# Mixture 1: low weight halves on VectorE, joins split anew, narrow spans issued by ScalarE

## What was changed

VectorE, not GpSimd, makes the low halves of experts 4 to 7, both of an expert's pair in its in-order stream after the results of the expert before; those of experts 0 to 3 stay on GpSimd. The results of expert 6 go to raw weight space, so their VectorE operations no longer wait for the indirect DMAs of expert 5. At the end GpSimd joins tiles 9 to 6 (it joined 9 to 4), VectorE first adds the last expert's ten tiles and then joins tiles 5 to 0 (it joined tiles 3 to 0, each right after adding it). Of each reload and store, SyncE issues the 112-row span and ScalarE the 13-row one; SyncE issued both.

```diff
+POOL_CLOSES = 6
...
+        def low_half(e, k):
+
+            return (split_low[k], e + 1) if e < FIRST + 2 else (later_low[k], e - FIRST - 1)
...
+        def result_tiles(e):
+            return m.raw[:, 0].rearrange("p (t d) -> p t d", d=D) if e == SPARSE[-1] else h.results
+
+        def reload_sums(queue, k, rows):
+            t0, n = RELOADS[k]
+            queue.dma_start(h.rows[rows, t0:t0 + n, 0:D],
+                            totals[0:N].rearrange("(t p) d -> p t d", p=P)[rows, t0:t0 + n]).then_inc(reloaded[k], 16)
+
+        def store_rows(queue, t0, n, rows):
+            if t0 >= POOL_CLOSES:
+                queue.wait_ge(pool_closed, T - t0)
+            else:
+                queue.wait_ge(closed, POOL_CLOSES - t0)
+            queue.dma_start(store[rows, t0:t0 + n], c.x[rows, t0:t0 + n]).then_inc(stored, 16)
...
-                sp.wait_ge(split_low[k], e - 1)
+                sp.wait_ge(*low_half(e - 2, k))
...
-            for k, (t0, n) in enumerate(RELOADS):
-                for rows in SPANS:
-                    sp.dma_start(h.rows[rows, t0:t0 + n, 0:D],
-                                 totals[0:N].rearrange("(t p) d -> p t d", p=P)[rows, t0:t0 + n]).then_inc(reloaded[k], 16)
+            for k in range(len(RELOADS)):
+                reload_sums(sp, k, SPANS[0])
...
-                for rows in SPANS:
-                    sp.dma_start(store[rows, t0:t0 + n], c.x[rows, t0:t0 + n]).then_inc(stored, 16)
+                store_rows(sp, t0, n, SPANS[0])
...
-            weights_low(FIRST + 2, 0)
             for e in SPARSE:
-                if e + 3 < EXPERTS:
-                    weights_low(e + 3, 0)
                 add_results(e)
-                if e + 2 < EXPERTS:
-                    weights_low(e + 2, 1)
-            for t in range(T - 1, 3, -1):
+            for t in range(T - 1, POOL_CLOSES - 1, -1):
                 close(t)
...
             take_hidden(last)
+            act.wait_ge(rows_turned, KC * len(SPARSE))
+            act.wait_ge(copied, 2 * len(SPARSE))
+            act.wait_ge(added, 16 * SLOT_TILES * len(SPARSE))
+            for k in range(len(RELOADS)):
+                reload_sums(act, k, SPANS[1])
+            for t0, n in BACK_STORES:
+                store_rows(act, t0, n, SPANS[1])
...
+            def weights_low(e, k):
+                v.wait_ge(split_high[k], e + 1)
+                half = halves[k]
+                nc.vector.tensor_tensor(m.split[:, e % 2, 1, half], m.raw[:, e % 2, half], m.split[:, e % 2, 0, half].bitcast(F32),
+                                        ALU.subtract).then_inc(later_low[k], 1)
...
-                if i:
+                if e == SPARSE[-1]:
+
+                    for k in range(2):
+                        v.wait_ge(*low_half(e, k))
+                elif i:
 
                     v.wait_ge(added, 16 * SLOT_TILES * i)
...
                 if e > FIRST:
                     take_results(e - 1)
+                if e + 2 < EXPERTS:
+                    weights_low(e + 2, 0)
+                if e > FIRST:
+                    weights_low(e + 1, 1)
...
                 add_weighted(last, t)
-                if t < 4:
-                    v.wait_ge(reloaded[2], 32)
-                    v.wait_ge(eo_out, DENSE_BEFORE[last] + T - t)
-                    nc.vector.tensor_tensor(c.x[0:P, t, :], c.x[0:P, t, :], h.rows[:, t, 0:D], ALU.add).then_inc(closed, 1)
+            for t in range(POOL_CLOSES - 1, -1, -1):
+                v.wait_ge(reloaded[1 if t >= 4 else 2], 32)
+                v.wait_ge(eo_out, DENSE_BEFORE[last] + T - t)
+                nc.vector.tensor_tensor(c.x[0:P, t, :], c.x[0:P, t, :], h.rows[:, t, 0:D], ALU.add).then_inc(closed, 1)
```

More of the change, by code:

```diff
@@ L2122, in stage_routed_experts @@
         loaded = [[c.semaphore(f"loaded{par}{k}") for k in range(2)] for par in range(2)]
-        split_high, split_low = ([c.semaphore(f"split_{part}{k}") for k in range(2)] for part in ("high", "low"))
+        split_high, split_low, later_low = ([c.semaphore(f"split_{part}{k}") for k in range(2)] for part in ("high", "low", "later"))
         reloaded = [c.semaphore(f"reloaded{k}") for k in range(len(RELOADS))]
@@ L2227, in add_results @@
                     nc.gpsimd.indirect_dma_start(
-                        totals, bass.IndirectOffsetOnAxis(ap=h.who[:, i % WHO, k:k + 1], axis=0), h.results[:, k, :],
+                        totals, bass.IndirectOffsetOnAxis(ap=h.who[:, i % WHO, k:k + 1], axis=0), result_tiles(e)[:, k, :],
                         None, compute_op=ALU.add).then_inc(added, 16)
@@ L2288, in hidden @@
             def hidden(e, first=0, last=len(HID_TILES)):
-                pe.wait_ge(split_low[0], e + 1)
+                pe.wait_ge(*low_half(e, 0))
                 if e in SPARSE:
@@ L2312, in outputs @@
             def outputs(e):
-                pe.wait_ge(split_low[1], e + 1)
+                pe.wait_ge(*low_half(e, 1))
                 for k in range(T):
@@ L2565, in take_results @@
                     v.wait_ge(out_made, at + 1)
-                    nc.vector.tensor_scalar(h.results[:, k, :], c.ps[:, bank("out", at), :], h.share[:, i % WHO, k:k + 1],
+                    nc.vector.tensor_scalar(result_tiles(e)[:, k, :], c.ps[:, bank("out", at), :], h.share[:, i % WHO, k:k + 1],
                                             None, ALU.mult).then_inc(result, 1)
```

## The computation

```python
edge_index = jnp.stack([src, dst])
...
xn = _layernorm(x, axis=-1)
x = x + _L1_gnn_ref(xn, L1_gnn_weight, edge_index) + _L1_mix_ref(xn[None], ...)[0]
x = x + _L1_ffn_ref(_layernorm(x, axis=-1)[None], L1_ffn_router_w, L1_ffn_w1, L1_ffn_b1, L1_ffn_w2, L1_ffn_b2)[0]
return x
```

```python
logits = (flat @ router_w).astype(jnp.float32)
sel_logits, expert_idx = jax.lax.top_k(logits, K)
weights = jax.nn.softmax(sel_logits, axis=-1)
...
h = jax.nn.gelu(jnp.einsum('ech,ehf->ecf', expert_inputs, w1) + b1[:, None, :])
out = jnp.einsum('ecf,efh->ech', h, w2) + b2[:, None, :]
...
gathered = out[se, slot_c] * sw[:, None].astype(out.dtype)
combined = jnp.zeros((n, Hc), out.dtype).at[st].add(gathered)
```

## The kernel as it stood

| | us |
|---|---|
| median of 3 runs (lowest, highest) | 1644.73 (1642.88, 1645.28) |
| profiled execution, its own time | 1643.33 |
| its span | 1641.6 |
| PE busy in the span | 1485.5 (90%) |
| PE busy from 1521 to 1642 us (121 us) | 98.54 |
| DVE busy there | 64.84 |
| POOL busy there | 60.62 |
| ACT busy there | 38.98 |

### One profiled run, no edit

How to read it: one execution, slowest core, us unless ns; L and a number is a source line. 1 busy time by engine, 2 the same in 40 slices (tenths; PEclk the granted TensorE clock), 3 DMA queues, 4 the chain that set the end, 5 groups by cost and what they waited for, 6 DMA issues and landing times. The chain is left out here.

```text
span 1641.6 us, 19320 instructions
## 1 busy us (share of the span) xinstructions
PE 1485.5 (90%) x7007; PEld 1204.0 (73%) x7007; DVE 807.0 (49%) x1218; ACT 567.0 (35%) x1095; POOL 329.6 (20%) x267
## 2 busy tenths in 40 slices
PE   1998899899999987978889989999997999979996
PEld 1556887699898766756667664888986988658775
DVE  8996554633223345253654531445456143365564
ACT  6933213211202003444556452432422332153431
POOL 1110003211101002331221210311210400027463
PEclk9999999999999998988999899999998999999998
DMA  2234002300100004035210002310001000033667
GB/s 71 56 69 108 26 1 89 116 26 0 58 1 1 0 3 138 1 95 136 73 69 1 26 1 69 98 52 27 26 1 57 4 26 1 1 104 100 192 104 162
DMA packets 88677, 89.88 MB, mean 55 GB/s; under 512 B 47158, under 2 KB 59320, under 8 KB 88457
## 3 DMA queue, kind: packets, MB, share of 16 engines
q1 hardware_dynamic: 81222, 80.42, 17.3%
q0 software_dynamic: 7360, 8.17, 3.2%
HBM read 53.84 MB, written 30.77 MB: 52 GB/s over the span
## 5 line engine op out<-in xcount | busy, mean ns | idle before, releaser
L1757 PE MATMUL ps<-mix_split,mix_hid 128*125 128x512 f32 (+1 forms) x780 | 186.4, 397 | 4.5 <-DVE routed_y L2544 4.5
L1757 PE MATMUL ps<-graph_w,graph_xt 128*125 128x512 f32 x720 | 176.9, 404 | 10.4 <-PEq L84 6.0
L1757 PEld LDWEIGHTS ps<-mix_split,mix_hid 128*125 128x125 f32 (+1 forms) x780 | 145.1, 187 | 40.8 <-DVE routed_y L2544 5.8
L1757 PEld LDWEIGHTS ps<-graph_w,graph_xt 128*125 128x125 f32 x720 | 136.2, 190 | 45.1 <-issue 6.1
L1757 PE MATMUL ps<-mix_y,mix_split 128*128 128x416 f32 (+1 forms) x792 | 152.9, 352 | 1.2 <-ACT routed_spare L2416 1.2
L1757 PEld LDWEIGHTS ps<-mix_y,mix_split 128*128 128x128 f32 x792 | 148.2, 188 | 4.1 <-ACT routed_spare L2416 1.6
L1565 PE MATMUL ps<-attention_probs,attention_v 125*128 125x250 f32 (+3 forms) x352 | 133.0, 461 | 0.5
L1618 ACT ACTIVATE attention_probs<-ps 125x250 f32<-125x250 f32 (+3 forms) x176 | 74.0, 430 | 101.4 <-PE ps L1551 56.0
L283 DVE TENSOR_TENSOR code_hot<-wide,gpair 125x2500 bf16<-125x2500 int16 x75 | 103.1, 1455 | 1.8 <-issue 1.3
L1550 PE MATMUL ps<-attention_ops 128*125 128x250 f32 (+3 forms) x176 | 99.2, 564 | 2.3 <-issue 1.4
L1675 DVE TENSOR_REDUCE small<-ps 125x1 f32<-125x512 f32 (+3 forms) x144 | 72.7, 548 | 54.3 <-PE ps L1523 33.7
(11 more groups left out here) (406 smaller groups left out, 2455.5 us busy)
## 6 DMA issues: line engine op xcount, KB each, us to landing
mix_raw<-in_L_ffn_W SPq DMA_DIRECT2D x16, 512.0 KB
mix_raw<-in_L_ffn_w SPq DMA_DIRECT2D x16, 512.0 KB, 5.0
adj<-counts SPq DMA_DIRECT2D x25, 218.8 KB
adj<-turned_counts SPq DMA_DIRECT2D x1, 5468.8 KB
sorted_rows<-attention_empty SPq DMA_DIRECT2D x10, 521.0 KB
routed_taken<-sorted_rows SPq DMA_DIRECT2D x5, 1042.0 KB, 5.5
turned_counts<-graph_other SPq DMA_DIRECT2D x20, 218.8 KB
first_nat<-in_L_gnn_Ws_neigh SPq DMA_DIRECT2D x3, 1024.0 KB
```

The lines of the kernel that those rows point to most:

```text
L1757: ins = nc.tensor.matmul(ps, l, r, start=(k == 0), stop=(k == len(pairs) - 1))
```

## Measured

Change in run time: -0.36%.

The kernel after took 1638.39 us (median of 8 runs, 1634.07 to 1641.06), the kernel before 1643.46 us beside it (8 runs, 1642.13 to 1645.28). The ratio is 0.9964, with a 95% interval of 0.9952 to 0.9976: about 5.9 us less, 3.9 to 7.9 us. The change made it faster, by a little.

A forecast was written before the change was run, and what follows sets the result against it. The prediction took the indirect adds, followed by reload, joins and stores, to set the end. 5.3 us from the earlier reload plus 1.1 us at the end, with a little more for earlier joins, made 6.7 us: 1638.0 us, between 1635.0 and 1641.5.

The forecast's parts named there:

- TensorE ends about 3.0 us sooner: Last stage: without GpSimd's subtractions holding VectorE, TensorE's 3.52 us standstill shrinks to 0.5 us; TensorE finishes near 1624.3, not 1627.33.
- The new buffer of expert 6 frees about 1.2 us, and up to 1 us more: Expert 6 no longer waits for expert 5's adds: of 1.6 us some 1.2 go, up to 1 us more by slack.
- The reload comes 5.3 us sooner: Behind the last indirect adds: the reload starts and ends about 5.3 us sooner, near 1625.2 instead of 1630.54.
- VectorE's subtractions cost nothing since its gaps hold them: Last stage: VectorE's eight added subtractions, under 1.4 us each, fit its gaps of some 3 us an expert.
- The joins end near 1629.5, not 1636.29, and the end gains 1.1 us: Kernel's end: six joins at 0.7 us end near 1629.5; stores take about 10 us, not 11.1.
- The indirect adds, not TensorE, set the end: Last stage: of two parallel chains, the indirect adds, followed by reload, joins and stores, set the end, not TensorE's products.
- The way to the other side: VectorE waits for ScalarE's high halves, delaying hidden tiles 1.4 us in each of four experts: 1648 us; slower given 0.06.

## Looking back

### Why the prediction was right, and where it was not

The forecast was 1638.0 us within 1635.0 to 1641.5; it took 1638.39 us. ("Within the stage" below is counted in one profiled execution of each kernel from the turning of expert 4's rows, about 99 us ahead of the end.) The main cause of the outcome is the one that it named. Before, GpSimd subtracted two weight halves back to back (1570.00 to 1575.25), and a VectorE operation with both inputs in SBUF took 4.59 us beside them instead of 0.69; TensorE and the indirect adds stood behind it. With only these two of the eight subtractions moved to VectorE, and nothing else of the change, the kernel took 1640.69 us (before: 1645.29 beside it, ratio 0.9967) and ended 3.8 us sooner within the last stage; with the rest of the change and no subtraction moved it ended 2.4 us sooner (1641.44 us), with all of it 5.25 us. The Trainium skill says in "SBUF — State Buffer", section "Who interferes with whom", that a VectorE instruction with two SBUF inputs contends with a GpSimd instruction that reads SBUF, since the port pair that the two share is an exclusive lock, and that issue order decides who blocks. The traces agree on the first: 4.59 us, and beside another GpSimd subtraction (1533.67 to 1536.04) four VectorE operations with one input in PSUM took 2.48 us, as they did in the kernel after with GpSimd at rest. On the order they do not bear it out throughout, as the last section shows.

- *TensorE ends about 3.0 us sooner.* Too small: 4.5 us (84.98 to 80.50 within the stage). The forecast counted the wait (3.52 to 0.46 us), but not that the 18 matmuls behind it had begun at the lower clock level (granted 0.50 for their first 2.4 us, 1.00 after the change) and took 5.75 us where they now take 4.45. The adds of expert 4 came 3.4 us closer behind those of expert 3, and those of expert 5 1.2 us closer behind those of 4: there VectorE had been held a second time by a GpSimd subtraction, 4.05 us for two operations. In both kernels that moved the pair alone this second distance stayed long (13.7 us; 13.9 before, 12.7 after).
- *The new buffer of expert 6 frees about 1.2 us, and up to 1 us more.* The first part is right: with the buffer taken away again the time from expert 5's first add to expert 6's grew by 1.3 us (11.42 to 12.69); between the two kernels that moved the pair alone, with and without the new buffer, it is 0.7 us (12.27 and 11.57). The 1 us more is not to be seen.
- *The reload comes 5.3 us sooner.* Its issue came 4.2 us sooner within the stage (75.25 to 71.05), and SyncE's first store, which waits for its end, 4.8 us (88.33 to 83.53), although TensorE gained more than was counted. This is the step that failed, by its premise that VectorE's subtractions cost nothing since its gaps hold them. VectorE had the time (1.2 us each, under the 1.4 of the forecast), but it also freed the raw weights 4.9 us sooner, and SyncE's next two loads then ran among expert 2's indirect adds, whose landing VectorE waits for before it writes expert 3's results. The time from expert 2's first add to expert 3's grew from 14.13 to 15.48 us (15.83 and 16.27 in the two others with all eight moved and the loads early); with these loads held back until the adds had landed it was 14.10 us, and the reload was issued 0.95 us sooner. Whether the end gains by that is not shown: SyncE's first store came only 0.09 us sooner then. Another 0.5 us was lost at the end of the chain (expert 6's first add to the reload, 11.05 to 11.53 us), which is within what single executions differ.
- *The joins end near 1629.5, not 1636.29, and the end gains 1.1 us.* The joins gained a little more than forecast: they finish 7.65 us sooner within the stage (93.94 to 86.29), where 6.8 were expected. The 1.1 us were to come behind the reload, with the stores in about 10 instead of 11.1 us. From SyncE's first store to the end it was 10.92 us before and 10.47 after, 0.45 us less; in the kernels with the old end it was 10.75 to 10.92, in those with the new one 10.00 to 10.47. The whole way from the reload's issue to the end did shrink by 1.05 us (24.00 to 22.95), but the other 0.6 us lie in the reload itself, where single executions differ as much. The time from the last join to the end rose from 5.3 to 7.7 us, since the stores are what ends last: 2.5 MB in 10.3 us at 243 GB/s (before, 11.1 us at 231 GB/s). The program explains why joins done early bring so little: SyncE, whose stores carry 112 of every 125 rows, waits for all three chunks of the reload before its first one, in both kernels (1630.68 before, 1623.93 after), although tiles 8 and 9 were joined by 1617.91. Only ScalarE's first, narrow store went out ahead, at 1617.93. A kernel without this wait was not run, and how much of the 0.45 us belongs to the joins and how much to ScalarE's issues was not taken apart.
- *The indirect adds, not TensorE, set the end.* So it was before. In the kernel after the two are level: its chain that ended last runs through TensorE's last matmul (1620.91) and VectorE's joins, which start at 1621.61, and the stores wait besides for the reload, which ended just before 1623.93.
- *The way to the other side, ScalarE's high halves holding up VectorE and the hidden tiles in each expert:* it did not happen. TensorE's stretches around the changed one kept their lengths (27.3 and 16.4 us), and the longest wait for VectorE within them is 0.46 us. Nor does its 1648 us follow from its price: four times 1.4 us is 5.6 us, which on top of 1638.0 and the lost 3.0 us makes 1646.6.

Of the 6.7 us that were forecast 5.25 us came in the profiled executions, and 5.1 us by the medians; the ratio's interval, 3.9 to 7.9 us, does not exclude 6.7. That the sum came out near has luck in it: the clock behind the wait, left out, and the price of the early loads, put at nothing, are 1.3 and 1.35 us with opposite signs. The time itself was met to 0.4 us also because the kernel before ran at 1643.46 us in the later runs, and not at the 1644.73 us from which the forecast had started.

### What to carry to other kernels

Look for VectorE operations that take several times their usual length, and for GpSimd work beside them: the fix is worth not only the wait but also the clock behind it, and two operations at the right place may do as much as all of them (1638.37 us with two moved, 1638.39 with eight). Work that becomes faster frees its inputs sooner, and the load that follows may then run among transfers that somebody waits for; ask for every freed buffer which transfer starts earlier, and what is moving at that time. A span of one execution compares only from a point that both traces share, and differences under about 0.7 us only when several kernels repeat them.

### What the runs showed of the hardware

Rows of GpSimd and VectorE in the kernel before:

```profile
1555.59 5.78 POOL L2212 TENSOR_TENSOR mix_split<-mix_raw,mix_split 128x1024 fp32r<-128x1024 f32 x2
1557.53 1.59 DVE L2518 TENSOR_TENSOR mix_hid<-routed_spare,mix_hid 128x512 fp32r<-128x512 f32 x1 [2.11 <-ACT mix_hid L2421]
...
1586.33 2.97 POOL L2212 TENSOR_TENSOR mix_split<-mix_raw,mix_split 128x1024 fp32r<-128x1024 f32 x1
1586.42 4.05 DVE L2518 TENSOR_TENSOR mix_hid<-routed_spare,mix_hid 128x512 fp32r<-128x512 f32 x2 [3.41 <-ACT mix_hid L2421]
...
1599.96 3.73 DVE L2518 TENSOR_TENSOR mix_hid<-routed_spare,mix_hid 128x416 fp32r<-128x416 f32 x1 [1.69 <-ACT mix_hid L2421]
1600.24 2.99 POOL L2212 TENSOR_TENSOR mix_split<-mix_raw,mix_split 128x1024 fp32r<-128x1024 f32 x1
```

VectorE's wait behind two subtractions in a row can be for one or for both. At 1571.22 it outlasted both (1571.22 to 1575.81; they ran from 1570.00 to 1572.96 and from 1572.33 to 1575.25). At 1557.53, beside another pair (1555.59 to 1558.56 and 1558.53 to 1561.37), the operation was done at 1559.12, 0.56 us after the first: it went in between. In the one case the record of the second subtraction starts 0.6 us before the first one's end, in the other 0.03 us; whether that decides is open. Nor does the earlier start protect it: at 1599.96 the operation began 0.28 us before the subtraction and still took 3.73 us, ending 0.46 us after it. By the starts in these records, then, it was not always the first that went first, unlike what the Trainium skill says of issue order in "SBUF — State Buffer", section "Who interferes with whom"; the start in a record need not be the moment of issue, so this is a doubt and no more.

In the other direction, GpSimd's indirect DMA took longer where VectorE worked on two SBUF inputs. The third one of expert 2 took 2.28, 2.32, 2.29 and 2.29 us in the four kernels whose VectorE subtracts two halves just before and beside it, and 1.54 us in the four others; from its start to the next was 2.59 us after, and 1.85 before. The same section of the Trainium skill infers that such an operation does not touch GpSimd's writing of descriptors, as it takes only the read side of the shared ports. Against that stand these four; for it stands the second indirect DMA of expert 2 in the same kernels, which ran beside the first of the two subtractions (1548.93 to 1550.50 and 1549.32 to 1550.53 in the kernel after) and took 1.57 us, as in the kernel before. No kernel isolated it.

Two loads, 1 MB in all, among expert 2's adds put off what waits for them by 1.4 to 2.1 us. And TensorE's lower clock is not a matter of the kernel alone: the same 24 matmuls, behind the same waits of 1.6 and 0.75 us, took 7.24 us in the kernel after (granted clock 0.92 in the mean of 1517.85 to 1540.40) and in the one with the later loads, and 5.81 to 5.84 us in the six others, of which the one without expert 6's buffer has the same instructions there.
